# Two graph layers on one core: other entry points for three engines' loops, another order of the weight preparation, a tile of its own for the base

## The chip, the cores and the metric

The kernel runs on one core of one Trainium2 chip. The metric is the device time of one execution in microseconds (us); lower is better. Every run is one launch over all 128 graphs.

## The reference, cut to what matters

```python
def reference(x, adj, L0_gnn_W, L1_gnn_W1, b1, gamma, beta, L1_gnn_W2, b2):   # x (128,128,512), adj (128,128,128)
    # layer 0
    agg = einsum('bij,bjf->bif', adj, x) / maximum(sum(adj, -1), 1e-6)
    x = layernorm(x + relu(einsum('bnf,of->bno', concat([x, agg], 2), L0_gnn_W)))      # W (512, 1024)
    # layer 1: two hypergraph convolutions, H = (adj != 0), w = first row of adj
    def conv(x, W, b):
        xw = einsum('ncd,hd->nch', x, W)
        m = (1 / H.sum(1))[:, :, None] * einsum('nce,nch->neh', H, xw)
        return (1 / (H @ w))[:, :, None] * einsum('nce,neh->nch', H, m) + b
    h = layer_norm(relu(conv(x, W1, b1)), gamma, beta)                                 # W1 (1024, 512)
    y = conv(h, W2, b2)                                                                # W2 (512, 1024)
    return layernorm(x + y + x)
```

The last line stands for what the two functions of the reference do together: the second layer adds its input to y, and the outer residual adds it again before the normalisation.

## The kernel before

**Work per graph.** A graph is one 128 x 128 adjacency and one 128 x 512 block of features. Each float32 operand of the large products is split into a high and a low float16 part (`x_hi`, `x_lo` and so on), and a product is three passes of TensorE: high by high, high by low, low by high. Graphs are handled in pairs (i, i+1). The weights are prepared once at the start in the same way: a bound of the magnitude is taken (ACT writes the absolute values and their sums, `w0_bound`, `w1_bound`, `w2_bound`), a power of two is derived from it (DVE `spread_top`, PE `spread_max`, DVE `weight_scale`), ACT writes the high parts (`w0_weights_high`, `w1_weights_high`, `w2_weights_high`), and DVE the low parts (`weights_low`). The first layer's matrix W1 is used as seven blocks (a Strassen-like scheme with products 1 to 7); the blocks T1, T2, T3 and T4N are sums that GpSimd (POOL) makes. T4N stands in `beta_rows` and can be made only when TensorE has read `beta_rows` for `make_v` (a product of the beta rows with W2, 16 float32 matmuls).

**Stages of a pair.** x is loaded and summed (`sum_x`, ACT), a scale comes from the sum (the x chain on DVE: `guard_x`, `floor_x`, `invert_x`, `scale_x`), ACT and DVE write `feat_hi` and `feat_lo` (`x_high`, `x_low`), DMA transposes them, and TensorE forms `xw` and `l0`. The layer-0 result is normalised into `x1`. TensorE multiplies `x1` by G (`aggregate_B`, `aggregate_A` into the one bank `gx_ps`); ACT must have copied B's result out (`gxB_copy`) before A may start (`aggregate_A_high`). Sums S1 to S4 of the results are split (`sums_high` on ACT, `sums_low` on DVE, tile `S_lo`) and feed products 5, 6, 3 and 7. The hidden rows `h` are normalised into `z`, transposed by DMA, multiplied by W2 into `u`, and by G into y; `residual1` adds y to `base_y`, which POOL has made from `x1`, `b2` and a row of `v` (`half_base`, `bias_base`, `base`).

**What sets the order.** Every engine runs its own hand-written list `iteration(i, e)`, in program order, with semaphores between engines. Calls with another offset of i belong to other pairs, so several pairs are in work at once. On each engine `iteration` is unrolled for the first pairs, then stands in a hardware loop over eight graphs (four calls per turn), and is unrolled again for the last pairs. PE, DVE, ACT and POOL have the loop `Fori(8, GRAPHS - 8, 8)`: 14 turns and so 13 returns from the end of the body to its start. The SP engine, which issues loads, stores and transposes, has a loop of its own.

**Where each body begins.** ACT's begins with `sum_x(i + 2)`, DVE's with `scale_adj(i)`, POOL's with `bias_u3(i - 4)`, PE's with `xw_high_passes(i)`.

**Tiles at the start.** `stage_a` (eight rows of 512) holds W0, then W2. From the second pair on its rows 0 to 3 are `base_y`, rows 4 and 5 are the output rows `r1`, and row 6 is `beta_y`; so the first `half_base` waits until all low parts of the weights are done (`w_lo_done` at `len(parts)`, 19), since it overwrites the source of W2. `normalise_x1` of graph n waits for `base_done` of graph n-1.

## Time and profile before

| | us |
|---|---|
| median of 3 runs | 2343.31 (2343.23 to 2343.73) |
| the profiled execution | 2346.76 |
| its span, first to last instruction | 2345.0 |
| PE busy | 2266.6 (97%) |
| DVE busy | 2000.2 (85%) |
| ACT busy | 1673.8 (71%) |
| POOL busy | 1378.5 (59%) |
| mean granted TensorE clock | 0.987 of full speed |

How to read it: the span is what the rows below add up to; the profiled execution took 1.76 us more than its span and 3.45 us more than the median of the undisturbed runs. PE is busy for nearly the whole span, so the time is the sum of PE's work and of the moments in which it has nothing to do. These lie in three places: the first 124 us, in which the weights are prepared, single short waits in the long middle part, and the last 60 us, in which the pipeline runs empty.

### The profile page before, as it was taken

The page shows a single profiled execution, that of the slowest core. Times are in us where ns is not written, and L with a number is a line of the kernel's source. Part 1 is how long each engine was busy: PE and PEld are TensorE (multiplying, and loading weights), DVE is VectorE, ACT ScalarE, POOL GpSimd, SP SyncE. Part 2 cuts the span into 40 slices and gives each one's busy share as a digit, 9 for nine tenths or more (in the row PEclk, how much of TensorE's full clock was granted, in tenths as well). Part 3 has the DMA queues.
Part 4 walks back from the last instruction along what each step waited for, and adds up shares of the span by engine and source line. Part 5 has one row for each costly group of instructions (what it writes and reads, how often), then busy time and mean ns, then how long its engine had stood idle before and what let it go on. Part 6 is the DMA issues. An engine that isn't in the chain of part 4 may idle for free. (4 is left out here: it accounts for less than half of the span.)

```text
span 2345.0 us, 45327 instructions
## 1 busy us (share of the span) xinstructions
PE 2266.6 (97%) x11626; PEld 1121.2 (48%) x11626; DVE 2000.2 (85%) x4981; ACT 1673.8 (71%) x2997; POOL 1378.5 (59%) x986
## 2 busy tenths in 40 slices
PE   7699999999999999999999999999999999999996
PEld 4344545444444544544445444544445444445442
DVE  5888888888888888988888888888988888888984
ACT  5677777777777777777777777777777777777774
POOL 2365665565565665665565565665666565566663
PEclk8799999999999999999999999999999999999998
DMA  5143343343333333333343343333333333333322
GB/s 180 27 86 86 77 87 85 73 89 86 76 87 86 76 87 85 75 88 85 72 90 86 77 85 86 78 85 85 81 82 88 73 87 86 77 85 89 81 47 61
DMA packets 464012, 193.54 MB, mean 83 GB/s; under 512 B 411888, under 2 KB 428288, under 8 KB 463808
## 3 DMA queue, kind: packets, MB, share of 16 engines
q1 hardware_dynamic: 463552, 190.92, 36.4%
q14 instruction: 185, 1.52, 0.2%
q0 software_dynamic: 256, 0.79, 0.1%
q8 instruction: 19, 0.31, 0.1%
HBM read 57.42 MB, written 33.55 MB: 39 GB/s over the span
## 5 line engine op out<-in xcount | busy, mean ns | idle before, releaser
L704 PE MATMUL uy_ps<-w_hi,zT 128*128 128x512 f16 x1024 | 390.7, 382 | 6.8 <-DVE stage_a L1498 6.8
L705 PE MATMUL uy_ps<-w_lo,zT 128*128 128x512 f16 x1024 | 389.8, 381 | 0.0
L422 POOL TENSOR_TENSOR S<-gxB 128x256 f32<-128x256 f32 x64 | 98.7, 1543 | 447.5 <-issue 424.3
L710 PE MATMUL uy_ps<-w_hi,zT 128*128 128x512 f16 x1024 | 242.6, 380 | 0.0
L852 ACT ACTIVATE z_hi<-h,nbh,sdh 128x1024 f16<-128x1024 f32 x128 | 157.9, 1234 | 84.5 <-DVE nbh L1474 84.5
L901 ACT ACTIVATE feat_hi<-x_in,x_scales 128x1024 f16<-128x1024 f32 x64 | 73.5, 1149 | 192.9 <-DVE x_scales L1322 136.9
L466 POOL TENSOR_SCALAR stage_a<-v_all,dn 128x512 f32<-128x512 f32 x128 | 210.5, 1645 | 0.0
L839 ACT ACTIVATE z_hi<-h,mvh 128x1024 f16<-128x1024 f32 x128 | 146.0, 1141 | 86.6 <-DMA zT<-z_lo 85.4
L465 POOL TENSOR_TENSOR stage_a<-x,b_all 128x512 f32<-128x512 f32 x128 | 164.0, 1281 | 64.6 <-DVE stage_a L1498 56.1
L551 PE MATMUL xw_ps<-w_hi,xT 128*128 128x512 f16 x512 | 195.8, 382 | 0.0
L552 PE MATMUL xw_ps<-w_lo,xT 128*128 128x512 f16 x512 | 195.4, 382 | 0.0
L1422 DVE TENSOR_TENSOR S_lo<-S,S_hi 128x1024 f16<-128x1024 f32 x64 | 78.4, 1225 | 136.6 <-issue 136.6
L440 POOL TENSOR_TENSOR T_diff<-T_diff,beta_rows 128x512 f32<-128x512 f32 x64 | 155.7, 2433 | 65.7 <-DVE beta_rows L1435 65.7
L551 PE MATMUL l_ps<-w_hi,xT 128*128 128x512 f16 x512 | 194.0, 379 | 0.0
L552 PE MATMUL l_ps<-w_lo,xT 128*128 128x512 f16 x512 | 194.0, 379 | 0.0
L435 POOL TENSOR_TENSOR h<-h,b_all 128x512 f32<-128x512 f32 x64 | 109.3, 1709 | 126.0 <-ACT h L986 126.0
L452 POOL TENSOR_TENSOR h<-h,b_all 128x512 f32<-128x512 f32 x64 | 81.4, 1273 | 172.7 <-ACT h L1011 172.7
L471 POOL TENSOR_TENSOR stage_a<-stage_a 128x512 f32<-128x512 f32 x128 | 163.2, 1275 | 10.9 <-POOL stage_a L466 3.5
L475 POOL TENSOR_TENSOR stage_a<-stage_a,x 128x512 f32<-128x512 f32 x128 | 163.5, 1277 | 5.0
L704 PEld LDWEIGHTS uy_ps<-w_hi,zT 128*128 128x128 f16 x1024 | 100.5, 98 | 132.2 <-issue 19.0
L832 ACT ACTIVATE h<-h 128x1024 f32<-128x1024 f32 x128 | 134.5, 1051 | 37.2 <-issue 35.9
L1481 DVE TENSOR_TENSOR z_lo<-h,z_hi 128x1024 f16<-128x1024 f32 x128 | 156.4, 1222 | 2.9 <-ACT h L857 2.8
(222 smaller groups left out, 6671.1 us busy)
## 6 DMA issues: line engine op xcount, KB each, us to landing
x_in<-in_x SPq DMA_DIRECT2D x128, 256.0 KB, 3.2
out<-stage_a SPq DMA_DIRECT2D x128, 256.0 KB, 2.2
adj_in<-in_adj_pair SPq DMA_DIRECT2D x128, 128.0 KB, 2.3
stage_a<-in_W0T SPq DMA_DIRECT2D x4, 512.0 KB, 6.8
stage_a<-in_W2T SPq DMA_DIRECT2D x4, 512.0 KB, 6.2
zT<-z_hi SPq DMA_TRANSPOSE x128, 3.3
zT<-z_lo SPq DMA_TRANSPOSE x128, 3.2
xT<-feat_hi SPq DMA_TRANSPOSE x64, 4.2
```

Of the source, the lines that this page charges most:

```text
L440: nc.gpsimd.tensor_tensor(u4, u4, u2, ALU.add).then_inc(u4_done, 2)
L465: nc.gpsimd.tensor_tensor(base_y[:, b, :], x1[:, s, :], b2_all[:, :], ALU.add).then_inc(half_done, 1)
L466: nc.gpsimd.tensor_scalar_mul(beta_y, v_all[:, :], dn[:, p, 2:3]).then_inc(beta_done, 1)
L471: nc.gpsimd.tensor_tensor(base_y[:, b, :], base_y[:, b, :], beta_y, ALU.add).then_inc(bias_done, 1)
L475: nc.gpsimd.tensor_tensor(base_y[:, b, :], base_y[:, b, :], x1[:, s, :], ALU.add).then_inc(base_done, 1)
L551: nc.tensor.matmul(ps[:, :], xT[:, q, 0, s * KD + k, :], w0_hi[:, first + k, :], start=(k == 0), stop=False)
L552: nc.tensor.matmul(ps[:, :], xT[:, q, 0, s * KD + k, :], w0_lo[:, first + k, :], start=False, stop=False)
L704: nc.tensor.matmul(uy_ps[:, :], zT[:, s, 0, k, :], w2_hi[:, k, :], start=(k == 0), stop=False)
L705: nc.tensor.matmul(uy_ps[:, :], zT[:, s, 0, k, :], w2_lo[:, k, :], start=False, stop=False)
L710: done = nc.tensor.matmul(uy_ps[:, :], zT[:, s, 1, k, :], w2_hi[:, k, :], start=False, stop=(k == KH - 1))
L852: nc.scalar.activation(z_hi[:, :], h[:, s, :], ACT.Identity, bias=nbh[:, :], scale=sdh[:, 1:2]).then_inc(z_hi_done, 1)
L1481: nc.vector.tensor_tensor(z_lo[:, :], h[:, s, :], z_hi[:, :], ALU.subtract).then_inc(z_lo_done, 1)
```

## The change

Three things are done.

1. **Loop bodies begin elsewhere.** The list of each of the three engines is turned: what stood at the head of `iteration(i)` now stands at the tail of `iteration(i - 2)` with the indices adapted. ACT's body begins with `x_high(i + 2)`, DVE's with `sums_low(i - 2)`, POOL's with `sum_1(i - 2)`. The order of the operations in time stays the same on ACT and POOL outside the first three pairs. On DVE the four operations of the x chain also move forward, by about ten operations, between the residual and the statistics of the second layer.
2. **The weights are prepared in another order.** W1's bounds, high and low parts are done during pair 0 and W2's during pair 2 in two halves of four each (before: W1's bounds and W2's bounds in pair 0, all other parts in pair 2). `spread_max` and the scales follow. The warm-up matmuls on PE, 14 + 8 + 8 + 12 before, are 14 + 16 + 18, with `make_G(0)` and `spread_max(2)` between them. On DVE six small operations for the first G come ahead of W0's scale.
3. **`base_y` has tiles of its own** and `beta_y` lies in `beta_rows`; so the first `half_base` waits for W0's and W1's low parts only (`W2_AT`, 11 of 19).

```diff
-        base_y = stage_a[:, 0:4, :]
+        base_y = sb("base_y", [P, 4, D])
-        beta_y = stage_a[:, 6, :]
+        beta_y = beta_rows[:, BANK // P:2 * BANK // P, :].rearrange("p k n -> p (k n)")
...
-                    pool.wait_ge(w_lo_done, len(parts))
+                    pool.wait_ge(w_lo_done, W2_AT)
...
             def iteration(i, e):                                  # POOL
-                if within(i - 4, GRAPHS):
-                    bias_u3(i - 4)
-                    bias_u4B(i - 4)
...
                     gxB2_low(i - 2)
+                    bias_u3(i - 2)
+                    bias_u4B(i - 2)
...
                 if is_first(i + 2):                               # PE
-                    warm_up(8)
-                    spread_max(2)
-                    warm_up(8)
+                    warm_up(16)
                 if within(i + 2, GRAPHS):
                     make_G(i + 2, 0)
                 if is_first(i + 2):
-                    warm_up(12)
+                    spread_max(2)
+                    warm_up(18)
                 if is_first(i):
                     make_v()
-                    spread_max(0)
...
                 if within(i, GRAPHS):
                     l0_low_passes(e % 2, 1)
+                if is_first(i):
+                    spread_max(0)
+                if is_first(i - 2):
+                    spread_max(1)
...
-            def w2_bound():
+            def w2_bound(first, end):
...
             def iteration(i, e):                                  # ACT
-                if within(i + 2, GRAPHS):
-                    sum_x(i + 2, (e + 1) % 4)
...
+                if within(i + 4, GRAPHS):
+                    sum_x(i + 4, (e + 2) % 4)
...
             def iteration(i, e):                                  # DVE
-                if within(i, GRAPHS):
-                    scale_adj(i, e % 2, 0, e)
...
+                if within(i - 2, GRAPHS):
+                    sums_low(i - 2)
```

**ACT, around the return of the loop.** `feat_hi,x_sum` is `sum_x`, `feat_hi<-x_in,x_scales` is `x_high`, `xw_hi` is `xw_high`. Before:

```order
L869 ACTIVATE sd<-mv,x_scales 128x1
L1005 ACTIVATE h<-T_diff,dn 128x512
L1176 REGISTER_ALU
L1176 COMPARE_AND_BRANCH
L896 ACTIVATE feat_hi,x_sum<-x_in 128x1024
L832 ACTIVATE h,sum_h<-h 128x1024
L875 ACTIVATE x_hi<-x 128x512
```

After:

```order
L887 ACTIVATE adjT_hi<-adj_ps 128x128
L845 ACTIVATE sdh<-sum_h,eps_scaled 128x1
L933 ACTIVATE xw_hi<-xw_ps,x_scales 128x512
L1180 REGISTER_ALU
L1180 COMPARE_AND_BRANCH
L900 ACTIVATE feat_hi<-x_in,x_scales 128x1024
L851 ACTIVATE z_hi<-h,nbh,sdh 128x1024
```

The branch moved from ahead of `sum_x` to ahead of `x_high`, eight operations later in the pair.

**DVE, around the return of the loop.** `h<-hy_ps` is the eviction `evict_Ab`, `deg<-deg` is `guard_deg`, `S_lo` is `sums_low`. Before:

```order
L1239 COPY dsum<-adj_ps 128x2
L1188 TENSOR_REDUCE deg<-adj_in 128x2
L1445 SCALAR_TENSOR_TENSOR h<-hy_ps,dn,h 128x512
L1769 REGISTER_ALU
L1769 COMPARE_AND_BRANCH
L1205 TENSOR_SCALAR adj_norm<-adj_in,deg,x_scales 128x128
L1370 TENSOR_SCALAR x<-r,mv,sd 128x512
```

After:

```order
L1223 COPY incT_be<-adj_in 128x2
L1196 TENSOR_SCALAR deg<-deg 128x2
L1779 REGISTER_ALU
L1779 COMPARE_AND_BRANCH
L1426 TENSOR_TENSOR S_lo<-S,S_hi 128x1024
```

The branch moved from ahead of `scale_adj` to ahead of `sums_low`.

**DVE, the x chain inside the body.** `x_sum` rows are `guard_x`, `floor_x` and `invert_x`, `x_scales<-x_tops,x_sum` is `scale_x`; `nbh` is `shift_h`, `adjT_lo` belongs to the adjacency. Before:

```order
L1343 TENSOR_TENSOR adjT_lo<-adj_ps,adjT_hi 128x128
L1294 REGISTER_ALU
L1297 TENSOR_SCALAR x_sum<-x_sum 128x1
L1474 SCALAR_TENSOR_TENSOR nbh<-mvh,sdh 128x1
L1303 TENSOR_SCALAR x_sum<-x_sum 128x1
L1290 SCALAR_TENSOR_TENSOR dn<-dsum,dcol 128x1
L1377 SCALAR_TENSOR_TENSOR x_lo<-x,x_hi 128x512
L1310 RECIPROCAL x_sum<-x_sum 128x1
L1457 SCALAR_TENSOR_TENSOR h<-hx_ps,dn,h 128x512
L1322 TENSOR_SCALAR x_scales<-x_tops,x_sum 128x2
```

After:

```order
L1507 BN_STATS st<-stage_a 128x6
L1314 RECIPROCAL x_sum<-x_sum 128x1
L1381 SCALAR_TENSOR_TENSOR x_lo<-x,x_hi 128x512
L1326 TENSOR_SCALAR x_scales<-x_tops,x_sum 128x2
L1209 TENSOR_SCALAR adj_norm<-adj_in,deg,x_scales 128x128
L1510 BN_AGGR mv<-st 128x2
L1474 RECIPROCAL sdh<-sdh 128x1
L1347 TENSOR_TENSOR adjT_lo<-adj_ps,adjT_hi 128x128
```

The chain now ends ahead of the second `adj_norm`, eleven operations earlier than before.

**ACT, the weights in the first pairs.** `w_hi,col_max` rows are bounds, `w_hi<-...,w_scale` rows are high parts; `h`, `zT`, `T_diff`, `S` and `beta_rows` are the sources of W1's blocks and `stage_a` that of W2; `gxB` is `gxB_copy`. Before:

```order
L1061 ACTIVATE w_hi,col_max<-zT 128x1024 x2
L875 ACTIVATE x_hi<-x 128x512
L1069 ACTIVATE w_hi,col_max<-stage_a 128x512 x8
L881 ACTIVATE G_hi<-adj_ps 128x128
...
L901 ACTIVATE feat_hi<-x_in,x_scales 128x1024
L881 ACTIVATE G_hi<-adj_ps 128x128
L1048 ACTIVATE w_hi<-h,w_scale 128x1024
L1048 ACTIVATE w_hi<-S,w_scale 128x1024
L1048 ACTIVATE w_hi<-beta_rows,w_scale 128x1024
L942 ACTIVATE gxB<-gx_ps 128x512
```

After:

```order
L1047 ACTIVATE w_hi<-S,w_scale 128x1024
L1047 ACTIVATE w_hi<-beta_rows,w_scale 128x1024
L895 ACTIVATE feat_hi,x_sum<-x_in 128x1024
L874 ACTIVATE x_hi<-x 128x512
L887 ACTIVATE adjT_hi<-adj_ps 128x128
L933 ACTIVATE xw_hi<-xw_ps,x_scales 128x512
L1068 ACTIVATE w_hi,col_max<-stage_a 128x512 x4
L900 ACTIVATE feat_hi<-x_in,x_scales 128x1024
L880 ACTIVATE G_hi<-adj_ps 128x128
L941 ACTIVATE gxB<-gx_ps 128x512
```

All seven high parts of W1 now stand ahead of the `sum_x` of pair 4, and four of W2's bounds between `xw_high` and the first `gxB_copy`.

## Rows read from the trace of the kernel before

**Rows 1.** Timeline of PE: first matmul of product 5; start, length in us, engine.

```profile
124.19 0.38 PE L522 MATMUL hz_ps<-w_hi,S_hi 128*128 128x512 f16 x1
...
368.39 0.38 PE L522 MATMUL hz_ps<-w_hi,S_hi 128*128 128x512 f16 x1
...
403.04 0.38 PE L522 MATMUL hz_ps<-w_hi,S_hi 128*128 128x512 f16 x1
...
437.93 0.38 PE L522 MATMUL hz_ps<-w_hi,S_hi 128*128 128x512 f16 x1
...
474.37 0.38 PE L522 MATMUL hz_ps<-w_hi,S_hi 128*128 128x512 f16 x1 [0.16 <-DVE S_lo L1422]
...
2195.19 0.38 PE L522 MATMUL hz_ps<-w_hi,S_hi 128*128 128x512 f16 x1
```

**Rows 2.** Waits of PE from 124 to 2196 us: total, times, longest.

```profile
PE gx_ps L508 <- ACT gxB L942: 14.9, 13, 1.4
PE hz_ps L522 <- DVE S_lo L1422: 4.3, 17, 0.4
```

**Rows 3.** Waits of ACT in the same stretch.

```profile
ACT feat_hi L901 <- DVE x_scales L1322: 134.4, 46, 3.5
```

**Rows 4.** Timelines of ACT and DVE around one return; in brackets idle before, releaser.

```profile
447.83 0.71 ACT L1005 ACTIVATE h<-T_diff,dn 128x512 f32<-128x512 f32 x1
451.22 1.06 ACT L896 ACTIVATE feat_hi<-x_in 128x1024 f16<-128x1024 f32 x1 [2.68 <-issue]
...
449.32 0.73 DVE L1445 SCALAR_TENSOR_TENSOR h<-hy_ps,dn,h 128x512 f32<-128x512 f32 x1
452.44 0.35 DVE L1205 TENSOR_SCALAR adj_norm<-adj_in,deg,x_scales 128x128 f32<-128x128 f32 x1 [2.39 <-issue]
```

**Rows 5.** Timeline of PE: `aggregate_A_high` in the pair of that return.

```profile
464.56 0.23 PE L508 MATMUL gx_ps<-G_hi,x_hi 128*128 128x128 f16 x1 [1.27 <-ACT gxB L942]
```

**Rows 6.** Timeline of ACT in the pair from 368.39, without a return.

```profile
388.30 1.15 ACT L901 ACTIVATE feat_hi<-x_in,x_scales 128x1024 f16<-128x1024 f32 x1 [2.66 <-DVE x_scales L1322]
...
391.96 0.58 ACT L942 ACTIVATE gxB<-gx_ps 128x512 f32<-128x512 f32 x1
```

**Rows 7.** Timeline of DVE ahead of `S_lo`, same pair.

```profile
398.69 1.25 DVE L1192 TENSOR_SCALAR deg<-deg 128x2 f32<-128x2 f32 x1
401.14 1.23 DVE L1422 TENSOR_TENSOR S_lo<-S,S_hi 128x1024 f16<-128x1024 f32 x1 [1.21 <-issue]
```

**Rows 8.** Two stretches: length, busy by engine, granted clock, DMA share, GB/s.

```profile
447.00:451.00 4.00, 4.00 (x21) 1.81 (x19) 2.73 (x11) 1.53 (x4) 3.70 (x4) 1.00 0.87 156
...
466.00:475.00 9.00, 8.84 (x42) 3.85 (x40) 6.56 (x16) 7.23 (x15) 6.84 (x6) 1.00 0.91 208
```

**Rows 9.** Waits of PE from 0 to 124 us.

```profile
PE gx_ps L508 <- ACT gxB L942: 13.7, 2, 10.5
...
PE l_ps L585 <- DVE adjT_lo L1343: 4.3, 1, 4.3
...
PE hz_ps L522 <- DVE S_lo L1422: 1.1, 1, 1.1
```

**Rows 10.** Timeline of PE: `make_v` ends, pair 2 begins, first `aggregate_A_high`.

```profile
50.55 0.38 PE L551 MATMUL xw_ps<-w_hi,xT 128*128 128x512 f16 x1
...
76.01 0.29 PE L508 MATMUL gx_ps<-G_hi,x_hi 128*128 128x128 f16 x1 [10.47 <-ACT gxB L942]
```

**Rows 11.** ACT and POOL from 40 us on, by line: busy, mean ns, idle before.

```profile
L1056 ACT ACTIVATE w_hi<-stage_a,w_scale 128x512 f16<-128x512 f32 x8 | 5.0, 710 | 0.0
L1069 ACT ACTIVATE w_hi<-stage_a 128x512 f16<-128x512 f32 x8 | 4.9, 617 | 0.0
...
L1048 ACT ACTIVATE w_hi<-beta_rows,w_scale 128x1024 f16<-128x1024 f32 x1 | 1.1, 1137 | 0.0
...
L465 POOL TENSOR_TENSOR stage_a<-x,b_all 128x512 f32<-128x512 f32 x2 | 3.9, 1925 | 8.4 <-DVE w_lo L1524 8.4
...
L414 POOL TENSOR_TENSOR beta_rows<-zT,S 128x1024 f32<-128x1024 f32 x1 | 2.4, 2359 | 0.0
```

More of the change, by code:

```diff
@@ L1048, in w1_weights_high, with w2_weights_high @@
                     nc.scalar.activation(hi, source, ACT.Identity, scale=scale).then_inc(w_hi_done, 1)
-            def w2_weights_high():
+            def w2_weights_high(first, end):
                 act.wait_ge(w2_scaled, 1)
-                for k in range(KH):
+                for k in range(first, end):
                     source, hi, _, scale = parts[W2_AT + k]
@@ L1063, in w1_bound @@
                                      accum_out=col_max[:, 3 + j:4 + j]).then_inc(w1_max_done, 1)
-            def w2_bound():
-                for k in range(KH):
+            def w2_bound(first, end):
+                for k in range(first, end):
                     act.wait_ge(w0_w2_loaded[k * PIECES // KH], 32)
@@ L1711, in iteration @@
                     adjT_low(i + 1)
+                if is_first(i):
+                    w1_all()
+                    spread_top(0)
                 if within(i - 6, GRAPHS):
@@ L1765, in iteration @@
                     evict_Ab(i - 2, 2 * ((e + 3) % 4))
+                if within(i + 2, GRAPHS):
+                    scale_adj(i + 2, (e + 1) % 2, 0, (e + 1) % 4)
+                if within(i, GRAPHS):
+                    normalise_x1(i + 1, 1)
+                if within(i - 2, GRAPHS):
+                    sum_u3(i - 2)
+                    negate_mean_h(i - 2)
+                if within(i + 4, GRAPHS):
+                    guard_x(i + 4)
+                if within(i - 4, GRAPHS):
+                    residual1(i - 4, 0, 2 * (e % 2), 2 * ((e + 2) % 4))
@@ new lines, in iteration @@
+                if within(i + 4, GRAPHS):
+                    floor_x(i + 4)
+                if within(i - 4, GRAPHS):
+                    stats1(i - 4, 0)
+                if within(i + 4, GRAPHS):
+                    invert_x(i + 4)
+                if within(i, GRAPHS):
+                    x1_low(i, 0)
+                if within(i + 4, GRAPHS):
+                    scale_x(i + 4, (e + 2) % 4)
+                if within(i - 4, GRAPHS):
+                    dve.wait_ge(st1_done, i - 3)
+                if within(i + 2, GRAPHS):
+                    scale_adj(i + 3, (e + 1) % 2, 1, (e + 1) % 4)
@@ new lines, in iteration @@
+                if within(i - 4, GRAPHS):
+                    aggregate1()
+                if within(i - 2, GRAPHS):
+                    invert_root_h(i - 2)
+                if within(i + 2, GRAPHS):
+                    adjT_low(i + 2)
+                if within(i - 2, GRAPHS):
+                    shift_h(i - 2)
+                if within(i, GRAPHS):
+                    node_bias_scale(i + 1, 1, 2 * e + 1)
+                    x1_low(i + 1, 1)
+                if within(i - 2, GRAPHS):
+                    evict_Ba(i - 2, 2 * ((e + 3) % 4) + 1)
@@ new lines, in iteration @@
+                if within(i, GRAPHS):
+                    node_scale(i, 0, 2 * e)
+                if within(i - 2, GRAPHS):
+                    evict_Bb(i - 2, 2 * ((e + 3) % 4) + 1)
+                if within(i + 4, GRAPHS):
+                    incidence(i + 5, e % 2, 1)
+                if within(i + 2, GRAPHS):
+                    xw_low(i + 2, (e + 1) % 4)
+                if is_first(i):
+                    weights_low(W1_AT + 4, W2_AT)
+                if within(i + 2, GRAPHS):
+                    G_low(i + 3, 2 * ((e + 1) % 4) + 1)
@@ new lines, in iteration @@
+                if within(i - 4, GRAPHS):
+                    invert_root1(i - 4)
+                if within(i + 2, GRAPHS):
+                    degree_sums(i + 3, 1)
+                if within(i + 4, GRAPHS):
+                    x_low(i + 4, (e + 2) % 4)
+                if within(i - 4, GRAPHS):
+                    shift1(i - 4)
+                if within(i - 2, GRAPHS):
+                    z_low(i - 2, 0)
+                if within(i, GRAPHS):
+                    node_scale(i + 1, 1, 2 * e + 1)
@@ new lines, in iteration @@
+                if within(i + 2, GRAPHS):
+                    residual0(i + 2, 0, (e + 1) % 4)
+                if within(i, GRAPHS):
+                    sum_3(i)
+                    sum_2(i)
+                if within(i + 4, GRAPHS):
+                    guard_count(i + 4)
+                if within(i - 4, GRAPHS):
+                    u_low(i - 3)
+                if within(i + 2, GRAPHS):
+                    stats0(i + 2)
+                if within(i, GRAPHS):
+                    gxA_low(i)
@@ new lines, in iteration @@
+                if within(i - 2, GRAPHS):
+                    negate_mean_h(i - 1)
+                if within(i, GRAPHS):
+                    sum_4(i)
+                if is_first(i):
+                    w2_top()
+                    spread_top(1)
+                if is_first(i - 2):
+                    weights_low(W2_AT + KH // 2, len(parts))
+                    first_node_scale()
+                if within(i + 2, GRAPHS):
+                    dve.wait_ge(st0_done, i + 3)
+                    positive_degree(i + 2)
+                    aggregate0()
@@ L1767, in _ @@
+                if within(i + 4, GRAPHS):
+                    weight_column(i + 4, e % 2)
+                    guard_deg(i + 4)
             for i in range(-4, 8, 2):
```

177 lines of the change are left out of this document (46 added, 131 removed).

## The prediction, made before the changed kernel was run

> **What bounds the kernel now.** I read the engines' busy shares first: TensorE (PE) is busy for 97% of the span, so everything else matters only where it makes PE wait. Then I followed one landmark of PE, the first matmul of product 5, through the timeline [rows 1]. The pair from 368.39 to 403.04 takes 34.65 us, and the reader can take that as the length of a pair in which PE waits for nothing. From 124.19 to 2195.19 there are 59 such distances, 2071.0 us in all. At 34.65 each they would take 2044.4, at 34.66 2044.9. So **about 26.1 us of the long middle part are waits or pushed work**. The loops return 13 times, which makes 2.0 us for each return. The pair from 437.93 to 474.37 shows it: 36.44, which is 1.8 too long; the rest falls on the pair ahead. The table of PE's waits names who is waited for [rows 2]: ACT's `gxB`, 14.9 us in 13 times, and DVE's `S_lo`, 4.3 us in 17. The remainder of the 26.1 (6.9) stands under no long wait; it is small change around the same places.
>
> **What a return costs the engine that returns.** ACT starts the operation ahead of its branch at 447.83 and the next one at 451.22, with 2.68 us idle, and nothing is waited for ("issue"). DVE starts its last at 449.32 and goes on at 452.44, with 2.39 idle [rows 4]. The sequencer runs ahead of the engine, so I count 3.4 us from the start of the operation ahead of the branch to the one behind it on ACT, and 3.1 to 3.4 on DVE. ACT's loss stays in its row of work: `gxB_copy` comes late and `aggregate_A_high` starts at 464.56 after 1.27 idle [rows 5].
>
> The Trainium skill, "Runtime: NRT & Kernel Launch", section "Instruction fetch mechanics", says that a taken branch whose target lies outside the engine's current window of instructions forces a DMA fetch before execution goes on. The idle times of 2.68 and 2.39 us agree with a stall at each return, wherever it stands in the period.
>
> **Part 1a, ACT's return ahead of `x_high`.** In an ordinary pair (from 368.39) ACT stands still ahead of `x_high` for 2.66 us until 388.30, waiting for `x_scales` [rows 6]. It does so nearly everywhere: 134.4 us in 46 times [rows 3]. The x chain on DVE now ends ten operations earlier, about 3 us by the durations of these operations, so `x_scales` no longer holds ACT. In ordinary pairs `x_high` could start at 385.64 plus little. In the pair of a return the 3.4 us run from the start of the last operation (about 384.95) to about 388.35. That is where `x_high` starts today in every ordinary pair. There `gxB` is done at 391.96 + 0.58 = 392.54, 24.15 into the pair. `aggregate_A_high` of the return's pair would have started 463.29 − 437.93 = 25.36 in, of which 0.39 is lateness that it brought along (1.82 too long, less 1.27 and 0.16 of idle, [rows 1, 5]). So 0.8 us of cover is left. **The 14.9 us go, and what ACT pushed behind them.** Without that cover each tenth beyond 0.8 costs 1.3 us in 13 returns.
>
> **Part 1b, DVE's return ahead of `S_lo`.** In the ordinary pair `guard_deg` begins at 398.69 and takes 1.25, to 399.94; `S_lo` begins at 401.14 after 1.21 idle and ends at 402.37, and PE needs it at 403.04 [rows 7, 1]. The slack is 0.67 behind `S_lo`, and 1.21 ahead of it. If the 3.4 us run from the start of `guard_deg` or shortly before it (398.2 to 398.7), `S_lo` runs from 401.6 to 402.1 and ends at 402.8 to 403.3. PE then waits 0 to 0.3. The x chain's four operations ahead of it are no longer in the first half, which doesn't change this place. I take 0.2 in each of the 13 returns, **−2.6 us given back**; the ends are 0 and 1.5 (rival B).
>
> **Part 1c, POOL's return.** It moves ahead of `sum_1`. POOL is busy for 59% of the span, its short body shows no stall at its returns, and none of PE's waits in the middle names it [rows 2]. Cost 0; if POOL lost the 3.4 us of the others there, up to 0.5 per return.
>
> Steady part: 26.1 − 2.6 = **23.5 us gained**. Its ends are 15 (only the two named waits go, 19.2, less 4) and 26.
>
> **Parts 2 and 3, the start.** PE's waits in the first 124 us [rows 9]: 13.7 for `gxB` in two times, of which 10.47 is one, at 65.54 to 76.01 [rows 10]; 4.3 for `adjT_lo`; 1.1 for `S_lo`. The long one comes from ACT, which has W2's bounds and all high parts in a row ahead of the first `gxB_copy`. The 4.3 go back to POOL's `half_base`, which stood 8.4 us waiting for all low parts [rows 11].
> - In the first pair, W1's bounds and high parts move ahead of `make_v`, but so do T1 and T2 on POOL, 2.36 each by the row of T4N [rows 11]. I let these cancel: pair 2 still begins at 50.55 [rows 10], give or take 4 us.
> - From there a chain leads to the first `aggregate_A_high`: T4N 2.36 and its high part 1.14 [rows 11], `sum_x` 1.25 (1.06 plus reading the sum, [rows 4]), small evictions of `x1`, the adjacency and `xw` 1.6, four of W2's bounds at 0.62, 2.5 [rows 11], `x_high` 1.15 and `gxB_copy` 0.58 [rows 6], `G_high` 0.3. Sum 10.9: `aggregate_A_high` at about 61.4 in place of 76.0, **14.6 gained**.
> - The 4.3 us for `adjT_lo` and the 1.1 for `S_lo` go too, since `half_base` waits for 11 parts of 19 and the last of these is written ahead of pair 2's middle: **5.4 gained**.
> - What is late next: four of W2's high parts, 4 × 0.71 = 2.8 [rows 11], now stand on ACT ahead of the evictions of pair 4. Part of it lies where ACT waits for `x_scales` today (2 us). **0.4 given back**, at the worst 5.
>
> Start: 14.6 + 5.4 − 0.4 = **19.6 gained**; ends 12 and 27. The buffers of their own remove a wait and add no work. The end of the program keeps its order.
>
> **Sum.** 23.5 + 19.6 = 43.1. The profiled execution's 2346.76 becomes 2303.7. It lies 3.45 above the median of the runs, so the forecast for the median is 2343.3 − 43.1 = **2300**. Its own range, from the ends of both parts (each rarely at its end together), is 2291 to 2314.
>
> **Rival B: DVE's return costs what it removes.** `guard_deg` takes 1.25 where its neighbours of two columns take some 0.15, because POOL holds it up. If the branch is taken only when `guard_deg` is done, at 399.94, `S_lo` starts at 403.3 and ends at 404.5, 1.5 late, 13 times: 19.7 of 26.1 stay. The gain is 6.4 + 19.6 = 26 and the time 2317. For it: the place has only 0.67 + 1.21 us of slack, half of the 3.4. Against it: at the present return DVE's branch passes while its last operation still runs. Chance 0.15.
>
> The Trainium skill, "SBUF — State Buffer", section "Who interferes with whom", says that DVE and GpSimd share a pair of ports as an exclusive lock for the whole instruction. The row of `guard_deg` agrees; by it this operation stays slow wherever POOL's operations of 1.3 us lie beside it.
>
> **Rival C: the start gains only its short waits.** Pair 2's first `sum_x` now waits behind T4N and seven high parts, so the chain through POOL, ACT and DVE may hold PE elsewhere (the first products of pair 2) for what `gxB` gives back. Then 5.4 come of 19.6, the gain is 28.9 and the time 2314. For it: all three engines are in this chain, and the weights' work isn't less, only earlier. Against it: the 10.47 has no other releaser than ACT. Chance 0.12.
>
> **Rival D, slower: the new return meets the loads.** The code of DVE's next body comes by DMA while, at the new place, the channels carry the transposes and the loads of x: share 0.91 and 208 GB/s from 466 to 475, against 0.87 and 156 at the present return [rows 8]. If the fetch stands behind those transfers and lands with them at 474.5, the stall is some 4.7 us longer, PE waits 4.9 in each return, 64 us, and the 26.1 go: 2343.3 − 19.6 − 26.1 + 64 = 2362. It decides from 3.5 us lost per return ((26.1 + 19.6) / 13). Against it: at share 0.87 the return took no more than 3.4. Chance 0.04.
>
> **The change doesn't do what it says:** the stall follows the branch, but the waits of PE were something else's (for instance x's arrival), and only the start gains: 2324. Against it: the 13 waits for `gxB` are as many as the returns. Chance 0.03.
>
> **Numbers.** Forecast 0.66, B 0.15, C 0.12, D 0.04, no steady gain 0.03. The range of 8 in 10, with B and C and the bound of the unknown costs: 2290 to 2322. About 0.2% is what a measurement of this kernel can tell from no change, 4.7 us. Faster by more than that: 0.94; within it: 0.02 (a mild D); slower: 0.04.
>
> **What the changed kernel's profile would show.** Right: product 5 keeps a distance of 34.66 in the pairs of a return too, within 0.4; ACT's waits for `x_scales` and PE's for `gxB` are gone; `S_lo` shows at most 0.35 at a return, and DVE's idle of about 2.4 stands ahead of it; the first `aggregate_A_high` comes near 61; `half_base` starts some 5 us or more earlier. Wrong: waits of PE for `S_lo` near 1.5 (B) or 5 (D) in 13 places; new waits of PE between 50 and 75 us for ACT or DVE that add up to 10 (C); a stall of POOL that makes `sum_1` late.

## The result and the profile after

The changed kernel takes **2328.18 us** (median of 4 runs, 2327.97 to 2328.98), the kernel before 2343.52 in the same comparison: ratio 0.9928, 95% interval 0.9916 to 0.9941, so 0.7% faster, 15.3 us. The forecast was 2300, the range 2290 to 2322. The sign is right, the size is not.

The profiled execution after has a span of 2326.4 us, 18.6 less than before. (The two differences, 15.3 and 18.6, aren't alike because the traced execution of the kernel before was 3.45 us slower than its median, and that of the changed kernel wasn't: 2328.20 against 2328.18.) PE's landmark of [rows 1], the first matmul of product 5, says where the 18.6 come from:

```profile
110.79 0.38 PE L521 MATMUL hz_ps<-w_hi,S_hi 128*128 128x512 f16 x1 [1.20 <-DVE S_lo L1426]
...
460.79 0.38 PE L521 MATMUL hz_ps<-w_hi,S_hi 128*128 128x512 f16 x1 [1.49 <-DVE S_lo L1426]
...
2176.70 0.38 PE L521 MATMUL hz_ps<-w_hi,S_hi 128*128 128x512 f16 x1
```

(Timeline of PE: start, length, engine, line; in brackets the idle time ahead and who ended it.) The second landmark comes 13.4 us earlier than before (124.19), and the 59 distances behind it take 2065.9 in place of 2071.0. So the start gave 13.4 of the forecast 19.6, and **the long middle part gave 5.1 of the forecast 23.5**. I call the 2065.9 less 59 × 34.66 = 2044.9 the *excess*: 21.0 us now, 26.1 before. The pair's length, 34.65 to 34.67 in quiet pairs, leaves 0.6 of doubt in it. The 26.1 come from one trace, of an execution 3.45 us slower than the median; where these 3.45 lie no trace shows, so 26.1 may be too high by as much.

The table of PE's waits from 124 to 2196 us (total, times, longest), the counterpart of [rows 2], has one line:

```profile
PE hz_ps L521 <- DVE S_lo L1426: 18.5, 13, 1.8
```

The waits for `gxB` are gone, as forecast. ACT's waits for `x_scales`, which were to go too, have shrunk from 134.4 us to 32.5, in 47 places. And the 13 returns still cost, 1.42 us each, now for `S_lo`. The timelines of ACT and DVE around one return, the counterpart of [rows 4] (`S_lo` is the operation behind DVE's branch, `x_high` the one behind ACT's):

```profile
441.03 0.69 ACT L933 ACTIVATE xw_hi<-xw_ps,x_scales 128x512 fp32r<-128x512 f32 x1 [0.28 <-PE xw_ps L556]
443.81 1.15 ACT L900 ACTIVATE feat_hi<-x_in,x_scales 128x1024 f16<-128x1024 f32 x1 [2.10 <-issue]
...
455.57 0.13 DVE L1223 COPY incT_be<-adj_in 128x2 f32<-128x2 f32 x1
455.62 0.16 DVE L1196 TENSOR_SCALAR deg<-deg 128x2 f32<-128x2 f32 x1
459.16 1.48 DVE L1426 TENSOR_TENSOR S_lo<-S,S_hi 128x1024 f16<-128x1024 f32 x1 [3.39 <-issue]
```

ACT is back after 2.8 us, with 2.10 idle. DVE stands idle for 3.39, and `guard_deg` in front of it takes 0.16, not 1.25 as in [rows 7]. (That pair was an exception: in the trace before, `guard_deg` took 1.25 to 1.28 in 6 of 59 pairs, those in which a POOL operation had begun 0.04 to 0.08 us ahead of it. In the other 53, in which POOL's began with it or was about to end, it took 0.15 to 0.16.)

In the trace the branch itself and the first record behind it can be found, though they don't count as work. The time between the two is the bare stall. Over the 13 returns of each kernel:

| | branch to next record, us | mean |
|---|---|---|
| ACT, before (ahead of `sum_x`) | 2.75 to 3.16 | 3.1 |
| ACT, after (ahead of `x_high`) | 2.40 to 2.57 | 2.5 |
| DVE, before (ahead of `scale_adj`) | 3.15 to 3.26 | 3.2 |
| DVE, after (ahead of `S_lo`) | 3.49 to 5.00 | 4.1 |

The same branch instruction costs between 2.4 and 5.0 us, by the place at which it stands. The restart to `S_lo` isn't the whole of it: in eleven of the 13 returns `S_lo` itself takes 1.47 to 2.20 us in place of 1.23, in six of them over 1.8. The return at 1156.38, timelines of POOL, DVE and PE:

```profile
1160.30 1.27 POOL L435 TENSOR_TENSOR h<-h,b_all 128x512 f32<-128x512 f32 x1 [2.78 <-ACT h L985]
...
1160.45 2.20 DVE L1426 TENSOR_TENSOR S_lo<-S,S_hi 128x1024 f16<-128x1024 f32 x1 [2.70 <-ACT S_hi L967]
...
1162.80 0.38 PE L521 MATMUL hz_ps<-w_hi,S_hi 128*128 128x512 f16 x1 [1.51 <-DVE S_lo L1426]
```

POOL's bias addition began 0.15 us ahead of `S_lo`, and `S_lo` took 1 us longer. In ordinary pairs the order is the other one: `S_lo` starts 0.6 to 1.1 us ahead of the addition and keeps its 1.23, and the addition takes up to 1.73 in place of 1.27.

So the price of a return depends on who comes first. In the eleven returns in which POOL's addition is running when `S_lo` starts, `S_lo` ends 6.05 to 6.29 us behind the branch, though the bare stall lies anywhere from 3.70 to 4.45. After the shortest stall (3.49) `S_lo` is 0.12 us ahead of POOL, ends 5.08 behind the branch, and the pair takes 35.16. After the longest (5.00) POOL is already done, `S_lo` takes 1.23 and ends at 6.60, and the pair takes 36.66. By the means, of the 1.42 us per return some 0.5 is the longer `S_lo` (1.69 against 1.23), and the rest is the stall. The second trace of the changed kernel agrees: in all its 13 returns `S_lo` ends 6.15 to 6.35 us behind the branch.

At the start, the waits of PE from 0 to 124 us, the counterpart of [rows 9]:

```profile
PE adj_ps L541 <- DVE adjT_lo L1347: 3.6, 2, 2.9
...
PE adj_ps L533 <- DVE adj_norm L1209: 3.0, 1, 3.0
...
PE gx_ps L507 <- ACT gxB L941: 2.6, 2, 1.8
...
PE hz_ps L521 <- DVE S_lo L1426: 1.2, 1, 1.2
```

The wait of 10.47 us is now 1.82, and the first `aggregate_A_high` stands at 59.73 (76.01 before, 61.4 forecast). The first product 5 comes 14.9 us earlier, and then the next pair takes 37.46 in place of 35.98.

### The profile page after: what moved, and what is told of

Its sections match the earlier page's. It is cut to its first block and busy times, and to the rows that moved or that the text cites. A ratio compares the mean times of both kernels' runs of the same rounds, so it can differ in the third digit from the quotient of the medians.

```text
span 2326.4 us, 45366 instructions
## 1 busy us (share of the span) xinstructions
PE 2262.8 (97%) x11638; PEld 1123.1 (48%) x11638; DVE 2018.5 (87%) x4981; ACT 1693.9 (73%) x2997; POOL 1360.5 (58%) x986
## 5 line engine op out<-in xcount | busy, mean ns | idle before, releaser
L466 POOL TENSOR_SCALAR beta_rows<-v_all,dn 128x512 f32<-128x512 f32 x128 | 211.4, 1651 | 0.0
L465 POOL TENSOR_TENSOR base_y<-x,b_all 128x512 f32<-128x512 f32 x128 | 166.3, 1299 | 71.0 <-DVE stage_a L1502 71.0
L452 POOL TENSOR_TENSOR h<-h,b_all 128x512 f32<-128x512 f32 x64 | 81.6, 1274 | 195.6 <-ACT h L1010 195.6
L435 POOL TENSOR_TENSOR h<-h,b_all 128x512 f32<-128x512 f32 x64 | 89.6, 1400 | 155.2 <-ACT h L985 152.3
L471 POOL TENSOR_TENSOR base_y<-base_y,beta_rows 128x512 f32<-128x512 f32 x128 | 163.7, 1279 | 10.9 <-POOL beta_rows L466 3.5
L1426 DVE TENSOR_TENSOR S_lo<-S,S_hi 128x1024 f16<-128x1024 f32 x64 | 84.4, 1319 | 98.5 <-issue 86.4
L475 POOL TENSOR_TENSOR base_y<-base_y,x 128x512 f32<-128x512 f32 x128 | 163.1, 1274 | 5.0
L856 ACT ACTIVATE h<-h,nbh,sdh 128x1024 f32<-128x1024 f32 x128 | 157.4, 1230 | 0.0
```

What stands on the lines that cost most here:

```text
L465: nc.gpsimd.tensor_tensor(base_y[:, b, :], x1[:, s, :], b2_all[:, :], ALU.add).then_inc(half_done, 1)
L466: nc.gpsimd.tensor_scalar_mul(beta_y, v_all[:, :], dn[:, p, 2:3]).then_inc(beta_done, 1)
L471: nc.gpsimd.tensor_tensor(base_y[:, b, :], base_y[:, b, :], beta_y, ALU.add).then_inc(bias_done, 1)
L475: nc.gpsimd.tensor_tensor(base_y[:, b, :], base_y[:, b, :], x1[:, s, :], ALU.add).then_inc(base_done, 1)
L856: nc.scalar.activation(h[:, s, :], h[:, s, :], ACT.Identity, bias=nbh[:, :], scale=sdh[:, 1:2]).then_inc(z_done, 1)
```

## The experiments

All times below are medians beside runs of the kernel before on the same chip. The excess and the second product 5 are read from each kernel's one trace as above.

| kernel | time, us | before | ratio, 95% interval | second product 5 at | excess |
|---|---|---|---|---|---|
| before | 2343.52 | | | 124.19 | 26.1 |
| changed | 2328.18 | 2343.52 | 0.9928 (0.9916 to 0.9941) | 110.79 | 21.0 |
| dve_back | 2307.18 | 2343.93 | 0.9846 (0.983 to 0.9863) | 108.06 | 0.8 |
| act_only | 2336.44 | 2343.93 | 0.9972 (0.9961 to 0.9983) | 122.32 | 14.4 |
| start_only | 2317.40 | 2343.93 | 0.9887 (0.987 to 0.9903) | 112.37 | 10.7 |
| chain_back | 2326.86 | 2343.93 | 0.9922 (0.9898 to 0.9946) | 114.83 | 16.7 |
| chain_only | 2329.33 | 2345.08 | 0.9933 (0.9911 to 0.9954) | 120.17 | 10.5 |
| tiles_only | 2344.11 | 2345.08 | 0.9998 (0.9988 to 1.0008) | 124.85 | 20.5 |
| loads_early | 2310.68 | 2345.08 | 0.9857 (0.9837 to 0.9878) | 107.73 | 3.8 |
| back_spread | 2302.32 | 2345.08 | 0.9824 (0.9803 to 0.9845) | 104.72 | −0.3 |
| changed again | 2327.77 | 2345.12 | 0.9927 (0.991 to 0.9943) | 108.45 | 21.9 |
| dve_back again | 2305.76 | 2345.12 | 0.9836 (0.982 to 0.9852) | 107.92 | 0.7 |
| back_spread again | 2306.99 | 2345.12 | 0.9841 (0.9824 to 0.9857) | 106.68 | −0.3 |
| dve_only | 2353.78 | 2345.12 | 1.0042 (1.0028 to 1.0056) | 124.45 | 28.5 |

**Is it the place of DVE's return?** The kernel dve_back is the changed one with DVE's list turned back:

```diff
 def iteration(i, e):                                  # DVE
+    if within(i, GRAPHS):
+        scale_adj(i, e % 2, 0, e % 4)
...
+    if within(i + 2, GRAPHS):
+        weight_column(i + 2, (e + 1) % 2)
+        guard_deg(i + 2)
     if within(i - 2, GRAPHS):
         sums_low(i - 2)
...
         evict_Ab(i - 2, 2 * ((e + 3) % 4))
-    if within(i + 2, GRAPHS):
-        scale_adj(i + 2, (e + 1) % 2, 0, (e + 1) % 4)
...
-    if within(i + 4, GRAPHS):
-        weight_column(i + 4, e % 2)
-        guard_deg(i + 4)
```

> The changed kernel with DVE's loop body beginning at scale_adj again, as before the change; the order of DVE's operations in time is kept as changed (the x chain forward too), and ACT, POOL and the weights are as changed. Theory, the place of the return decides: the 13 waits of PE for S_lo, 18.5 us in the changed kernel's trace, go; the return's idle of about 2.4 us stands ahead of adj_norm again and PE doesn't feel it, since ACT is no longer late in the same pair. 2328.2 - 18.5 = 2309.7, between 2308 and 2312. Rival, DVE's return costs PE something wherever it stands: before the change the pair ahead of a return took 35.0 to 35.2 in place of 34.66, so 13 x 0.3 to 0.6 stay and new waits add to them: 2314 to 2320. Rival, the waits for gxB return with it (they were DVE's doing and not ACT's): 2324 or more.

It takes 2307.18 us, and every pair from the second on takes 34.66 to 34.67; PE's table of waits between 124 and 2170 us is empty. The timeline of DVE at a return:

```profile
431.84 0.73 DVE L1449 SCALAR_TENSOR_TENSOR h<-hy_ps,dn,h 128x512 f32<-128x512 f32 x1
433.91 0.34 DVE L1209 TENSOR_SCALAR adj_norm<-adj_in,deg,x_scales 128x128 f32<-128x128 f32 x1 [1.33 <-issue]
```

The return still costs DVE 1.33 us of idle time, and PE doesn't feel it. This kernel differs from the changed one in DVE's list alone, so the excess of 21 us, but for 0.8, came from the one place to which DVE's branch was moved.

**What makes the stall long there?** In the trace the packets that carry code have a queue of their own (q14). In the changed kernel such a packet starts 1.2 to 2.6 us behind DVE's branch and takes up to 1.75 us; in dve_back it starts 1.0 us behind it and takes 0.3 to 0.6. The stretches from the branch to the next record, in the columns of [rows 8] (the last two numbers are the share of the DMA engines, which can exceed 1 because a packet counts whole where it starts, and GB/s), first changed, then dve_back, then loads_early (below), and last the same stretch of DVE's return in the kernel before:

```profile
454.42:458.80 4.38, 4.38 (x22) 2.02 (x21) 1.35 (x7) 3.41 (x7) 1.63 (x2) 1.00 1.10 208
```

```profile
430.90:433.70 2.80, 2.80 (x15) 1.27 (x13) 1.67 (x5) 2.24 (x5) 1.10 (x2) 1.00 0.13 25
```

```profile
450.23:453.54 3.31, 3.31 (x17) 1.54 (x16) 1.35 (x7) 2.21 (x4) 1.13 (x1) 1.00 1.15 175
```

```profile
449.10:452.25 3.15, 3.15 (x17) 1.38 (x16) 0.95 (x2) 1.03 (x2) 1.60 (x2) 1.00 0.45 62
```

At the old place the DMA engines are nearly idle once the chain of x is early (share 0.13, 25 GB/s), at the new one they are full. In the kernel before, DVE's return of 3.2 us had a share of 0.45; the 0.87 of [rows 8] belongs to a window that begins 2.1 us ahead of DVE's branch. The SP queue tells with what they are full: in the changed kernel it issues x's loads just ahead of the branch at 454.42, and the transposes just behind it.

```profile
454.31 0.33 SPq L300 DMA_DIRECT2D x_in<-in_x  x1
454.83 0.33 SPq L301 DMA_DIRECT2D x_in<-in_x  x1
455.22 1.25 SPq L311 DMA_TRANSPOSE xT<-feat_hi  x1
```

loads_early leaves DVE's return where the change put it and moves the loads of x:

```diff
 def iteration(i, e):                                  # SP
+    if within(i + 4, GRAPHS):
+        load_x(i + 4, (e + 2) % 4)
     if within(i - 4, GRAPHS):
         z_complete(i - 4)
...
     if within(i + 4, GRAPHS):
         load_adj(i + 4, e % 2)
-        load_x(i + 4, (e + 2) % 4)
```

> The changed kernel with SP's two loads of x issued ahead of the stores and transposes of the first z (some 19 us earlier in the pair) and not between the loads of the adjacency and the transposes of x; all else as changed, so DVE's return stands ahead of sums_low. Theory, the return is dear there because its fetch of code meets the loads of x and the transposes (4.1 us on average from the branch to the next record, against 2.4 to 2.6 on ACT in a quiet stretch and 2.8 for DVE's own return at its old place): from branch to the next record 3.2 to 3.6 us, PE's waits for S_lo 5 to 10 us in place of 18.5, the time 2316 to 2324. Rival, the stall's length has nothing to do with the loads (it is the queue of DVE's own fetches, or the length of the body): 4.1 us and 18.5 as in the changed kernel, the time within 2 of 2328. A second rival: the loads at their new time hold up ACT's fetch, and gxB waits come back.

From branch to next record it is now 3.05 to 3.50 us (mean 3.25) in place of 4.1, and `S_lo` takes 1.23 in all 13 returns, since it starts 0.03 to 0.40 us ahead of POOL's addition:

```profile
451.43 0.16 DVE L1197 TENSOR_SCALAR deg<-deg 128x2 f32<-128x2 f32 x1
453.90 1.22 DVE L1427 TENSOR_TENSOR S_lo<-S,S_hi 128x1024 f16<-128x1024 f32 x1 [2.32 <-ACT S_hi L968]
```

PE's waits from 124 to 2170 us:

```profile
PE hz_ps L522 <- DVE S_lo L1427: 1.0, 4, 0.3
```

18.5 us have become 1.0 (waits under 0.15 us aren't in this table; the excess of 3.8 is 0.3 per return). The time is 2310.68, 5 us below the range that I expected: I had not reckoned that `S_lo` would get away from POOL as well. The share of the DMA engines is as high as in the changed kernel (1.15 against 1.10), so full engines alone don't make the 4.4: what is under way when the fetch begins matters, and here the loads of x were it. The edit also let the transposes of x be issued 1.2 us earlier against the branch (0.42 us ahead of it in place of 0.80 behind). So with both transposes close to the branch, and no loads, the stall is short.

chain_back shows the same by accident. It is the changed kernel with the x chain back at its old places on DVE:

```diff
-    if within(i + 4, GRAPHS):
-        guard_x(i + 4)
...
     if within(i + 2, GRAPHS):
         adjT_low(i + 2)
+    if within(i + 4, GRAPHS):
+        guard_x(i + 4)
```

(and `floor_x`, `invert_x`, `scale_x` likewise).

> The changed kernel with the four operations of the x chain on DVE (guard_x, floor_x, invert_x, scale_x) at their old places, between adjT_low and node_scale; all else as changed. Theory: x_high waits some 2.7 us for x_scales again in every pair, and the return of ACT, which stands at the same place and costs 2.1 us of idle time, falls into that wait; gxB keeps 0.8 us of cover and PE sees nothing: 2328.2, within 2. Rival, the earlier chain is what takes the waits for gxB away: PE waits for gxB again, 0.5 to 1.3 us in each of 13 returns, 2335 to 2345.

Its waits for `S_lo` shrink instead of staying:

```profile
PE hz_ps L521 <- DVE S_lo L1426: 9.9, 19, 1.8
```

With the chain late, `x_high` is late, and the loads of x follow the branch by 0.5 us (branch at 1018.64, first load issued at 1019.14) instead of preceding it. In most of its returns the code's packet starts 1.1 to 1.3 us behind the branch and the stall is 3.2 to 3.5; in the one at 1996.14, where the first load follows by 0.03 us only, the packet starts at 2.1 and the stall is 4.3. dve_only (below) has DVE's branch at the same place too, with the loads 0.7 us behind it: 3.1 to 3.8, 3.5 on average. Of ACT the expectation held in part: there is no wait for `gxB`. But in eleven returns `S_lo` starts 0.32 us behind the end of ACT's `S_hi`, so that what PE still waits is ACT's lateness and not DVE's stall. The time, 2326.86, lies within the 2 us that were expected, by luck: the excess fell by 4.3 us, and the second product 5 came 4.0 us later.

**What freed the middle part?** act_only is the kernel before with ACT's list begun at `x_high`, chain_only the one before with the x chain moved forward and no list turned, start_only the changed kernel with all three lists turned back.

> The kernel before with ACT's loop body beginning at x_high, and nothing else: DVE, POOL, the x chain, the weights and the tiles are as before. Theory: the waits for gxB (14.9 us, 13 times) go with what they push, since ACT stands 2.7 us at x_high for x_scales anyway; the 4.3 us for S_lo stay at first sight: 2343.5 - 19 = 2324.5, between 2321 and 2329. Rival: ACT's return and the wait for x_scales add up, because DVE's own return, in the same pair, makes x_scales later too: less than 8 us gained, 2336 or more.

> The kernel before with only the four operations of the x chain on DVE at their earlier places; loop bodies, weights and tiles as before. Theory, from start_only (14 returns at the old places, yet product 5 needs only 2055.6 us from its second pair to its sixtieth pair after, against 2071.0 before): the chain's place alone gives most of that, because x_high no longer waits for x_scales behind ACT's late sum_x, and a late ACT catches up there. 59 distances of product 5 near 2056, no wait of PE for gxB, the time 12 to 17 us under the kernel before on the same chip. Rival, start_only's shorter middle part came from the order of the weights or from the tiles: then the distances stay near 2071 and the time within 3 of the kernel before.

> The changed kernel with all three loop bodies beginning where they began before: what is left of the change is the order of the weights' preparation, the tiles of base_y and beta_y, and the x chain's earlier place on DVE. Theory, the parts add up: the start gives its 13.4 us (the first matmul of the second product 5 at 110.79 in place of 124.19) and the returns cost what they cost before, 26 us: 2343.5 - 13.4 = 2330.1, between 2328 and 2333. Rival, the x chain's earlier place frees ACT for its return as well, since x_high no longer waits for x_scales behind a late sum_x: the waits for gxB of 1.1 us each shrink, 2315 to 2324. Rival, the start's gain needs the turned bodies: above 2335.

PE's waits in act_only and then in chain_only:

```profile
PE gx_ps L508 <- ACT gxB L942: 6.2, 13, 1.1
PE hz_ps L522 <- DVE S_lo L1422: 2.8, 13, 0.3
```

```profile
PE l_ps L551 <- DVE r L1351: 3.3, 12, 0.5
PE hz_ps L522 <- DVE S_lo L1422: 2.3, 12, 0.2
```

With ACT turned alone, 0.5 us of each wait for `gxB` stays: DVE's own return lies in the same pair, makes `x_scales` late, and `x_high` waits for that (4.2 us from ACT's branch to `x_high`, against 2.7 in the changed kernel). That is the rival of act_only's expectation, and its time of 2336 came. The edit takes 11.7 us off the excess where I expected the whole 19. The chain alone takes off 15.6 without any turned list, and start_only, whose first rival came true, has nearly the same excess, 10.7, so neither the order of the weights nor the tiles have a part in it. Both together, in dve_back, take off 25.3. The prediction had ACT's turn as the cause and the chain as its helper; they are two halves. How large each half is, the traces tell only roughly: tiles_only has the order of the kernel before in the middle part, and its excess is 20.5 and not 26.1. Either its tiles make the 5.6 us, or the excess differs by that much from one trace to another; no run separates the two. By the times, ACT's turn alone brings 7.5 us and the chain alone 15.8. On top of the chain, ACT's and POOL's turns bring 10.2: dve_back is start_only with these two lists turned, 2307.18 against 2317.40 on the same chip.

**Does DVE's turn bring anything by itself?** dve_only is the kernel before with DVE's list begun at `sums_low`.

> The kernel before with DVE's loop body beginning at sums_low and nothing else (x chain, ACT, POOL, weights, tiles as before). Theory: ACT's return ahead of sum_x still makes x_scales and gxB late (10 to 15 us of waits for gxB in 13 times), and DVE's return adds waits for S_lo of 0.3 to 0.7 each, so the body's place on DVE brings nothing by itself: within 5 of the kernel before. Rival: with the two returns apart, each is absorbed by itself, 8 or more under it.

```profile
PE gx_ps L508 <- ACT gxB L942: 11.2, 13, 1.3
PE hz_ps L522 <- DVE S_lo L1422: 11.0, 16, 1.0
```

It is slower than the kernel before, by 0.42%, and the excess is 28.5: less for `gxB`, more for `S_lo`. It came out 4 us beyond what I had expected. The excess explains 2.4 of the 8.7; the rest stays open, and its runs scatter from 2350 to 2358.

**The start.** tiles_only is the kernel before with only the third part of the change:

```diff
-        base_y = stage_a[:, 0:4, :]
+        base_y = sb("base_y", [P, 4, D])
-        beta_y = stage_a[:, 6, :]
+        beta_y = beta_rows[:, BANK // P:2 * BANK // P, :].rearrange("p k n -> p (k n)")
...
-                    pool.wait_ge(w_lo_done, len(parts))
+                    pool.wait_ge(w_lo_done, W2_AT)
```

> The kernel before with only the tiles of base_y and beta_y and half_base's wait for 11 low parts in place of 19; order and loop bodies as before. Theory of the prediction: the wait of PE for adjT_lo (4.3 us) goes and with it nothing else, since all the weights' low parts still stand on ACT and DVE ahead of the same work: the second product 5 at 120 in place of 124.19, 3 to 5 us gained. Rival: the wait is covered at once by another one (DVE's x_lo or the later gxB of 3.25), under 1.5 us gained.

Its waits from 0 to 124 us:

```profile
PE gx_ps L508 <- ACT gxB L942: 14.5, 2, 10.4
PE hz_ps L522 <- DVE S_lo L1422: 6.2, 1, 6.2
```

The wait of 4.3 us for `adjT_lo` is gone, and 5.1 more stand at `S_lo` (1.1 before): W2's low parts stand on DVE ahead of it. They take longer, because POOL no longer waits for them and works beside them. The eight, before and in tiles_only:

```profile
81.27 5.38 DVE L1524 SCALAR_TENSOR_TENSOR w_lo<-stage_a,w_scale,w_hi 128x512 f16<-128x512 f32 x8
```

```profile
80.36 9.42 DVE L1524 SCALAR_TENSOR_TENSOR w_lo<-stage_a,w_scale,w_hi 128x512 f16<-128x512 f32 x8
```

Nothing is gained, ratio 0.9998. So the tiles by themselves bring nothing; what they bring together with the new order no run shows, since none has the new order without them.

In the changed kernel four of W2's low parts were put ahead of the first `G_low` of pair 4. POOL works beside them, and they take 5.67 us (the other four, at 106.15 in the same trace, 2.72); PE waits 3.0 for `adj_norm` behind them, and 2.9 for `adjT_lo`. DVE in dve_back, the same place:

```profile
76.19 5.66 DVE L1528 SCALAR_TENSOR_TENSOR w_lo<-stage_a,w_scale,w_hi 128x512 f16<-128x512 f32 x4
81.78 0.28 DVE L1249 SCALAR_TENSOR_TENSOR G_lo<-adj_ps,G_hi 128x128 f16<-128x128 f32 x1
```

back_spread is dve_back with these parts moved, and four of W2's high parts on ACT:

```diff
-    if is_first(i - 2):                                   # DVE
-        weights_low(W2_AT, W2_AT + KH // 2)
...
+    if is_first(i - 4):                                   # DVE
+        weights_low(W2_AT, W2_AT + KH // 2)
     if within(i - 4, GRAPHS):
         negate_mean_h(i - 4)
...
+    if is_first(i - 2):                                   # ACT
+        w2_weights_high(KH // 2, KH)
     if within(i, GRAPHS):
         root0(i + 1, 1, e)
...
-    if is_first(i - 2):
-        w2_weights_high(KH // 2, KH)
     if within(i + 4, GRAPHS):
         sum_x(i + 4, (e + 2) % 4)
```

> The kernel dve_back (the changed one with DVE's body beginning at scale_adj again) with two groups of W2's parts moved: the four low parts on DVE from ahead of the first G_low of pair 4 (there they take 5.7 us beside GpSimd's work, and PE then waits 3.0 for adj_norm) to ahead of negate_mean_h, where DVE stands 2.6 us for ACT; and the four high parts on ACT from ahead of sum_x to ahead of root0, where ACT stands 5.2 us. Theory, the 13 us that the start gained are held down by these two places: the waits of 3.0 for adj_norm and 2.2 for adjT_lo shrink, 2 to 4 us less than dve_back, the second product 5 at 104 to 106 in place of 108.06. Rival, DVE is busy for nearly all of that stretch, so that its work sets the end wherever it stands: within 1 of dve_back.

Moved, the four take 3.74 us, where DVE stood idle for 2.57:

```profile
82.72 3.74 DVE L1528 SCALAR_TENSOR_TENSOR w_lo<-stage_a,w_scale,w_hi 128x512 f16<-128x512 f32 x4
86.39 0.14 DVE L1468 TENSOR_SCALAR mvh<-sum_h 128x1 f32<-128x1 f32 x1
```

The wait for `adj_norm` is gone, the one for `adjT_lo` has grown from 2.2 to 3.2, and the pair between the first two product 5 takes 33.56 in place of 37.50. So 3.9 us of this pair hung on the two moved groups; which of the two it was, no run separates.

**Once more on one chip.** The changed kernel, dve_back and back_spread side by side:

> The changed kernel once more, beside the others on one chip: 0.9925 of the kernel before, 15 to 19 us less. Product 5 from its second place to 59 pairs later in 2066, PE's waits for S_lo 13 times near 1.4.

> The kernel dve_back once more: if the return's place on DVE alone makes the difference to the changed kernel, 18 to 22 us under it on this chip too, with no wait of PE for S_lo in the middle; if the 21 us of the first comparison were partly the chips' difference, 12 to 16.

> The kernel back_spread once more: 3 to 5 us under dve_back on the same chip if the two moved groups of W2's parts are what shortens the start (3.3 us by the two traces); within 1.5 if that was scatter of the start, whose time differs by several us between runs of one kernel.

dve_back is 22.0 us under the changed kernel here; by the runs of two chips it was 21.0. Its trace has one wait for `S_lo` in the middle, 0.8 us. Between dve_back and back_spread nothing is settled: back_spread is 1.2 slower here, and was 4.9 faster by the runs of two chips. Its pair is shorter again (33.72 against 38.88), but its first product 5 came at 72.96 against 69.05, ahead of either moved group. The start of one kernel scatters too: back_spread's two traces have it at 71.16 and 72.96. dve_back and back_spread both beat the kernel before and the changed one, by 1.6% and 0.9%.

## Why the prediction was wrong, step by step

- **The bound.** Right: PE, with 2.0 us for each of 13 returns. dve_back, with an excess of 0.8, shows that nearly all of the 26.1 could be had.
- **Part 1a, ACT's return.** Right: 2.10 idle ahead of `x_high`, no wait for `gxB`. Its premise that `x_scales` no longer holds ACT was right only in part: 32.5 us of the 134.4 stay. And the step gave ACT's turn the credit alone. The runs split the excess that goes: turn alone 11.7, chain alone 15.6, both 25.3.
- **Part 1b, DVE's return: this step failed.** Its two lengths were taken from other places: 3.4 us from the returns of ACT and DVE as they were, and 1.23 for `S_lo` from an ordinary pair. Where the branch passes was right, 454.42, which is 30.0 us behind the last product 5 (29.8 to 30.3 forecast). From there to the start of `S_lo` it was 3.9 to 5.4 us and not 3.4 (the bare stall 3.5 to 5.0, 4.1 on average, where DVE's old return had 3.2), and `S_lo` took 1.23 to 2.20. −2.6 us became −18.5 in waits, and −21.0 in excess. loads_early confirms it: with the stall at 3.25 and `S_lo` at 1.23, PE waits about 0.3, near the 0.2 that the step had for these lengths. The arithmetic was sound, the price was that of another place.
- **Part 1c, POOL's return.** Right as to its own stall. What I missed is POOL's ordinary work. In pairs without a return `S_lo` starts 32.4 us into the pair; at a return of the changed kernel POOL's addition begins some 33.9 us into it. An `S_lo` that is late by more than the 1.5 us between them comes behind the addition, and the price jumps from 0.3 to 0.5 us (loads_early, and the one stall of 3.49) to 1.5 and more.
- **The start.** `aggregate_A_high` came 16.3 us earlier (14.6 forecast). The 5.4 for the short waits didn't come: the table now has waits for `adj_norm` and `adjT_lo` (3.0 and 3.6) and still 1.2 for `S_lo`. The step costed W2's second half on ACT (2.8 us) and left out DVE's low parts of the first half, 5.67 us ahead of pair 4's `G_low`. Start: 13.4 in place of 19.6.
- **Rival B** had the right size (1.5 us per return, against 1.42) with the wrong reason: `guard_deg` took 0.16, and the branch had passed 1.2 us ahead of it. Nor does this operation stay slow wherever POOL works beside it: in the trace before it was slow in 6 pairs of 59.
- **Rival D** had the right reason, at a fraction of its price: the fetch meets the loads, for 0.9 us more and not for 4.7. "Against it: at share 0.87 the return took no more than 3.4" was a misreading for DVE, whose return had a share of 0.45 (ACT's had the 0.87, at 3.05 us), and I gave the mechanism only its extreme. The section "Instruction fetch mechanics" of the Trainium skill's page "Runtime: NRT & Kernel Launch", which I had cited for the stall, says that the target's page comes by DMA; the runs here add that on ACT and DVE the stall's length goes with what the DMA engines are doing, 2.4 to 5.0 us.
- **Rival C** was half right: waits moved within the start, for some 6 of the 20 us.

Sum by the traces: forecast 23.5 + 19.6 = 43.1; measured 5.1 + 13.4, and 0.1 at the end, 18.6 (15.3 between the medians). Of the 24.5 that are missing, 18.4 stand in the middle part, nearly all of it part 1b's, and 6.2 in the start.

## What to carry to other kernels

A loop's return is a stall with a variable price. Place it where the engine has idle time on both sides and where no large DMA is under way, and take its price from a return in like traffic, or keep the whole span from the quietest to the worst as the range. When an operation with little slack starts late, look at what the neighbouring engine does at the later time, since its own length may change too. And when two late engines meet in one pair, undo each alone before you give either the credit.

## What the runs showed of the hardware

- The bare stall of a taken branch at the end of a loop body of eight graphs, from the branch to the next record: on ACT 2.4 to 2.75 us in a quiet stretch (share 0.01 to 0.03) and 2.75 to 3.16 in the kernel before, at a share of 0.87 to 0.99; on DVE 2.8 to 3.1 in a quiet stretch (share 0.13 in most), 3.15 to 3.26 in the kernel before (0.45 to 0.51), 3.05 to 3.50 among transposes (1.10 to 1.26), and 3.5 to 5.0 behind loads of 512 KB (0.98 to 1.22).
- The returns of POOL and PE show no such stall: 0.25 to 0.29 us and 0.26 to 0.30 in both kernels. It isn't only the length of the body: one turn has 129 records on POOL, 396 on ACT, 614 on DVE and 841 on PE in the trace of the kernel before. What decides, no run here shows.
- A two-input DVE operation of 1.23 us takes up to 2.20 when a POOL operation of 1.27 us starts 0.15 us ahead of it; when it starts 0.33 us ahead of POOL's, it keeps 1.22 and POOL's takes 2.03 (loads_early, at 453.90). `guard_deg`, of two columns, took 1.25 to 1.28 when POOL's operation had begun 0.04 to 0.08 us ahead of it, and 0.15 to 0.16 when POOL's began with it.
- One kernel's time scatters by up to 10 us between runs on one chip (the kernel before: 2339.07 to 2349.02 in thirteen runs), while the middle part of the changed kernel repeats to a microsecond (excess 21.0 and 21.9 in two traces). The two traces of back_spread differ by 1.9 us in their spans, and all of it stands ahead of the second product 5 (104.72 and 106.68). What causes it was not looked into.
